# A filler pattern on GpSimd moved from behind each indirect transfer to directly ahead of the next one, with its width by case

**Profiler page.** One profiled execution on the slowest core, in us unless ns is written; L12 is line 12 of the kernel. 1 busy time (PEld: TensorE's weight loads), 2 busy tenths in 40 slices (PEclk: granted clock), 3 DMA queues, 4 the chain that ended last, 5 costly groups with the idle time before them and its releaser, 6 DMA issues.

```text
span 624.3 us, 15747 instructions
## 1 busy us (share of the span) xinstructions
PE 509.0 (82%) x3928; PEld 464.3 (74%) x3928; DVE 393.3 (63%) x1785; ACT 343.4 (55%) x816; POOL 439.2 (70%) x806
## 2 busy tenths in 40 slices
PE   2948899699879999889996089975798978899872
PEld 2637889688879989788884078773798878899771
DVE  5688576522266877987897749888577632122554
ACT  3644464644446886757864077855465564355330
POOL 1487888888877448588588516887788888666543
PEclk9998899999989999999998579987799999899996
DMA  6925847566595544765220553421466675766894
GB/s 190 323 58 181 255 167 216 177 207 248 193 322 189 190 175 144 253 220 186 78 99 30 135 205 139 161 86 39 170 221 210 216 231 191 266 224 226 283 311 137
DMA packets 88021, 117.89 MB, mean 189 GB/s; under 512 B 11848, under 2 KB 60880, under 8 KB 87936
## 3 DMA queue, kind: packets, MB, share of 16 engines
q1 hardware_dynamic: 76208, 96.75, 46.3%
q0 software_dynamic: 9312, 19.16, 8.8%
q10 hardware_dynamic: 2416, 0.99, 0.6%
HBM read 26.57 MB, written 26.19 MB: 84 GB/s over the span
## 4 chain that ended last, share of the span: by engine, by line
PE 34%; POOL 20%; issue 13%; DVE 10%; DMA 10%; SPq 6%; ACT 5%; POOLq 0%; DVEq 0%; ACTq 0%
PE ps_g L718 7%; POOL rows L1549 7%; PE ps_y L732 7%; POOL results L1578 6%; DMA xin<-rows 6%; POOL still L1535 5%; PE ps_h L723 4%; PE ps_u L723 3%; DVE xres L1308 2%; SPq L438 2%; PE w L660 2%; PE ps_x L712 2%; PE w L630 2%; PE w L661 1%; SPq L481 1%
## 5 line engine op out<-in xcount | busy, mean ns | idle before, releaser
L1578 POOL DMA_INDIRECT results<-raw_gu,idx x163 | 161.8, 993 | 85.4 <-ACT raw_gu L941 43.6
L1549 POOL DMA_INDIRECT rows<-zz,s_idx x128 | 128.6, 1005 | 32.1 <-issue 14.1
L732 PE MATMUL ps_y<-dn_t,raw_gu 128*128 x978 | 141.6, 282 | 7.5 <-ACT raw_gu L941 6.3
L718 PE MATMUL ps_g<-x_t,raw_dn 128*128 128x128 f32 x978 | 140.6, 281 | 0.0
L732 PEld LDWEIGHTS ps_y<-dn_t,raw_gu 128*128 128x128 f32 x978 | 125.2, 195 | 14.1 <-issue 13.0
L718 PEld LDWEIGHTS ps_g<-x_t,raw_dn 128*128 128x128 f32 x978 | 125.1, 196 | 3.0 <-issue 2.8
L931 ACT ACTIVATE x_t<-ps_x,bf_c,gf_c 128x128 f32<-128x128 f32 x163 | 75.2, 462 | 63.9 <-PE ps_x L712 63.9
L941 ACT COPY raw_gu<-ps_y 128x128 f32<-128x128 f32 x163 | 42.9, 263 | 115.7 <-PE ps_y L732 115.3
L1535 POOL IOTA still<- 128x200 int32 x291 | 90.3, 310 | 5.8
L935 ACT ACTIVATE sil<-ps_g 128x384 f32<-128x384 f32 x163 | 80.0, 491 | 25.0 <-PE ps_g L718 24.4
L712 PE MATMUL ps_x<-ident,xin 128*128 128x128 f32 x163 | 46.7, 286 | 54.3 <-DMA xin<-rows 52.3
(11 more groups left out here) (167 smaller groups left out, 751.0 us busy)
## 6 DMA issues: line engine op xcount, KB each, us to landing
raw_dn<-gu_t SPq DMA_DIRECT2D x163, 384.0 KB
xin<-rows SPq DMA_DIRECT2D x163, 64.5 KB
yg<-results SPq DMA_DIRECT2D x15, 512.0 KB, 5.2
results<-raw_gu,idx POOLq DMA_INDIRECT x163
rows<-pads SPq DMA_DIRECT2D x40, 64.5 KB
rows<-pads SPq DMA_DIRECT2D x5, 451.5 KB
rows<-zz,s_idx POOLq DMA_INDIRECT x128, 2.3
out<-xres SPq DMA_DIRECT2D x7, 256.0 KB, 3.3
```

The source lines that it names most:

```text
L718: t = pe.matmul(ps_g[k][:, c, :], ws[:, k4, c * P:(c + 1) * P], x_t[:, k, :], start=True, stop=True)
L732: t = pe.matmul(ps_y[:, 0, :], h_t[:, k4, c * P:(c + 1) * P], dn[:, bass.ds(off + c * D, D)], start=(c == 0), stop=(c == FC - 1))
L1549: pool.indirect_dma_start(xs, bass.IndirectOffsetOnAxis(s_idx[n][:, c, k:k + 1], 0), zz[n][:, k, c, :], None).then_inc(scat[n], 16)
L1578: pool.indirect_dma_start(yt, bass.IndirectOffsetOnAxis(idx[:, ky:ky + 1], 0), yb[:, ky, :], None).then_inc(yst[ky], 16)
```

**Starting point.**

| what | value |
|---|---|
| median of 3 runs | 626.36 us (626.11 to 630.98) |
| the profiled execution | 626.24 us, span 624.3 us |
| PE busy | 509.0 us (82%) |
| DVE busy | 393.3 us (63%) |
| ACT busy | 343.4 us (55%) |
| POOL busy | 439.2 us (70%) |
| chain that ended last | PE 34%, POOL 20%, issue 13%, DVE 10%, DMA 10%, SP's queue 6%, ACT 5% |

**Reference program.**

```python
logits = normed @ router_w.T
top_v, top_i = jax.lax.top_k(softmax(logits), 2)
gates = jax.nn.softmax(top_v, axis=-1)
comb = jnp.sum(one_hot(top_i, E) * gates[..., None], axis=1)
for e in range(E):
    out = out + comb[:, e, None] * _swiglu(normed, gate_up_w[e], down_w[e])
out = out + _swiglu(normed, shared_gate_up_w, shared_down_w)
...
x = x + 0.5 * ffn(layernorm(x))
x = x + attn(layernorm(x))      # windows of 128, 32 largest scores kept
x = x + 0.5 * ffn(layernorm(x))
```

**Change tried.** The pattern is written directly ahead of an indirect transfer instead of behind the one before. Where nothing else of those cases lies between two transfers it has 460 columns instead of 200, behind a copy 230, and behind the end of attention there is none; the first transfer has none either. For a block's transfer it stands ahead of the waits for the result and the index, for a step's first transfer behind the wait for the copy of the numbers.

```diff
+PAUSE, PAUSE_BEHIND_COPY = 460, 230
...
-        still = sb("still", [P, 2, 200], I32)
+        still = sb("still", [P, 2, PAUSE], I32)
...
+            columns = 0
+
             def apart_in_time():
 
-                n = next(rests)
-                if n >= 2:
-                    pool.wait_ge(rested, n - 1)
-                pool.iota(still[:, n % 2, :], pattern=[[1, 200]], base=0, channel_multiplier=0).then_inc(rested, 1)
+                nonlocal columns
+                if columns:
+                    n = next(rests)
+                    if n >= 2:
+                        pool.wait_ge(rested, n - 1)
+                    pool.iota(still[:, n % 2, 0:columns], pattern=[[1, columns]], base=0, channel_multiplier=0).then_inc(rested, 1)
+                columns = PAUSE
+
+            def copied():
+
+                nonlocal columns
+                columns = min(columns, PAUSE_BEHIND_COPY)
...
                 pool.wait_ge(ids, R + 1)
                 apart(pool)
+                copied()
...
                     for c in range(2):
+                        apart_in_time()
                         pool.indirect_dma_start(xs, bass.IndirectOffsetOnAxis(s_idx[n][:, c, k:k + 1], 0),
                                                 zz[n][:, k, c, :], None).then_inc(scat[n], 16)
-                        apart_in_time()
                         turn()
...
                 pool.tensor_tensor(xr, xr, rn[:], ALU.add).then_inc(x2_done, 1)
+                columns = 0
                 turn()
...
                     pool.tensor_copy(idx[:, ky:ky + 1], xin[:, k4, D:D + 1].bitcast(I32)).then_inc(idx_cp, 1)
+                    copied()
                 else:
+                    apart_in_time()
                     pool.wait_ge(y_sb, B + 7)
                     pool.wait_ge(idx_cp, B + 5)
                     apart(pool)
                     pool.indirect_dma_start(yt, bass.IndirectOffsetOnAxis(idx[:, ky:ky + 1], 0),
                                             yb[:, ky, :], None).then_inc(yst[ky], 16)
-                    apart_in_time()
```

**After the run.** Slower: a run takes 2.6% more time than it did.

The changed kernel takes 642.11 us against 626.15 us of the kernel before, both as medians of ten runs: a ratio of 1.0265, 95% interval 1.0231 to 1.0299. It is slower by 2.65%, about 16.6 us (0.0265 x 626.15). The profiled execution's span is 641.2 us.

The account below looks back on a forecast made before the run. GpSimd was taken to set the pace where it scatters. Of 35 us added, about 12 us were counted as paid (a little more by stretches), some 3 us given back: 636 us forecast, range 620 to 646 us.

Parts of the forecast that it names:

- GpSimd sets the pace of these stretches: Where GpSimd scatters, as from 508 to 534 us: the chain stays on it, so the pattern is paid in full.
- a transfer's length does not depend on what stands ahead: GpSimd's indirect transfers: each takes 0.98 us, whatever stands ahead of it.
- the lengths: Pattern 0.53 us for 460 columns, 0.34 us for 230; periods about 1.71 us without a copy, 1.65 us with one.
- the share that was paid: Whole kernel: of 35 us more GpSimd time about a third, 12 us, on the path, as 30 of the pattern's 90 us.
- the 2 us spared behind attention's end: Transfers behind attention's end: each spared about 0.25 us, eight times.
- summed by stretches: 3 us in the first scatters, 8 us up to 160 us, 4 us each at 310 to 352 and 484 to 540 us.
- how the placement gives time back: Where a transfer waits for its own copy: pattern inside the 0.67 us gap, period 2.12 to 1.87 us, some 3 us back.
- the earlier copy: Index copied 0.25 us earlier, next load may start earlier; with wider spacing part of the faster case, about 616 us (over 1% faster: 0.22).

**Why the direction was right and the cost too small.**

**What slowed the kernel.** The main cause is the width of 460 columns ahead of the 129 transfers that have no copy in front. There the pattern lasts 528 ns instead of 310, and the period from transfer to transfer goes from 1.49 to 1.70 us. With the widths alone set back to 200 columns the kernel took 616.43 us instead of 642.11. By the ratios to the kernel before, 0.9859 and 1.0265, the widths so cost 25.4 us, and the placement gave 8.8 us back; the difference is the 16.6 us measured. That the 230 columns behind a copy have a small part in it is worked out, not run: the 129 periods without a copy grow by 0.21 us and the 133 with nothing but a copy by 0.03 us over those with 200 columns, 27 and 4 us.

**Right: GpSimd sets the pace of these stretches, and a transfer's length does not depend on what stands ahead.** With no pattern at all the transfers took 978 and 980 ns, against 1005 and 993 before, the kernel 601.14 us, and GpSimd's share of the chain fell from 20% to 3%. With the pattern written to a single partition, which leaves it nearly as long (501 ns), the kernel still took 639.38 us: GpSimd's time is the cost, not its traffic.

**Right: the lengths.** From the patterns of 31 and 200 columns, 0.53 us was estimated for 460 columns and 0.34 us for 230; 0.528 and 0.325 were measured, and the periods came out at 1.70 and 1.64 us for 1.71 and 1.65. The period with a copy was already 1.62 us before, by the median, where the prediction had 1.60: it grew by 0.02 us and not by 0.05.

**Wrong: the share that was paid.** The prediction had 35 us of added GpSimd time (the 2 us spared behind attention's end are not in that sum), took the pattern's 30 us on the chain of its 90 us in all, and let a third, 12 us, count. That was the term mis-sized: about 31 us were added, and 25.4 us of them were paid. The chain follows one of several paths that can be almost equally long. Where it runs over TensorE, GpSimd may be as tight. From 53 to 107 us the chain of before runs mostly over TensorE (PE), with no piece on GpSimd (POOL); it is led by these shares by line:

```profile
by line: PE ps_y L732 15.3%; PE ps_g L718 13.8%; PE ps_h L723 8.1%; DMA xin<-rows 7.8%; PE w L660 6.9%; PE w L661 6.4%; PE ps_u L723 6.2%; PE w L676 6.0%; PE w L630 5.9%; issue 4.7%; SPq L438 3.6%; SPq L496 3.1%; ACT zz L845 3.1%; PE ps_x L
```

Yet in GpSimd's own timeline of that stretch hardly anything was free: apart from the 0.16 to 0.17 us ahead of each transfer it has three gaps of 0.8 us, each behind GpSimd's own copy of the numbers. An extract:

```profile
91.18 0.98 POOL L1578 DMA_INDIRECT results<-raw_gu,idx  x1 [0.17 <-issue]
92.18 0.31 POOL L1535 IOTA still<- 128x200 int32 x1
92.66 0.98 POOL L1578 DMA_INDIRECT results<-raw_gu,idx  x1 [0.17 <-issue]
93.66 0.31 POOL L1535 IOTA still<- 128x200 int32 x1
93.91 0.18 POOL L1573 COPY idx<-xin 128x1 int32<-128x1 int32 x1
94.25 1.00 POOL L1549 DMA_INDIRECT rows<-zz,s_idx  x1 [0.16 <-PE ps_x L712]
```

After the change the same work (53 to 111 us) has the chain on GpSimd:

```profile
by line: issue 21.7%; POOL rows L1562 20.9%; POOL still L1540 19.3%; POOL results L1594 14.7%; POOL idx L1587 3.8%; PE ps_g L719 3.4%; DMA xin<-rows 3.1%; PE w L661 2.7%; PE w L631 2.6%; PE ps_u L724 2.2%; PE ps_x L713 1.9%; PE w L677 1.7%;
```

The prediction also summed by stretches, to 19 us in all, and that was nearer. With the wide patterns only behind the 104th transfer and 200 columns ahead of it, the kernel took 630.63 us: 10.5 us belong to the early part, and the late part costs 14.9 us against 200 columns throughout.

**Wrong: how the placement gives time back.** It was to save some 3 us over a dozen blocks, where a gap of 0.67 us stood between an index copy and the transfer, by putting the pattern inside the gap and bringing the period from 2.12 to 1.87 us. Such gaps stand between 546 and 568 us. The gap was not the copy's. Busy times of that stretch before (PE, PEld, DVE, ACT, POOL, then the granted clock and DMA) have TensorE without a break, and the timeline of after still has 2.12 us:

```profile
546.00:568.00 22.00, 22.00 (x197) 22.00 (x197) 5.54 (x10) 11.28 (x31) 14.26 (x30) 0.99 0.65 230
```

```profile
569.82 0.99 POOL L1594 DMA_INDIRECT results<-raw_gu,idx  x1 [0.66 <-issue]
570.83 0.19 POOL L1587 COPY idx<-xin 128x1 int32<-128x1 int32 x1
570.96 0.33 POOL L1540 IOTA still<- 128x230 int32 x1
571.94 0.98 POOL L1594 DMA_INDIRECT results<-raw_gu,idx  x1 [0.65 <-issue]
```

The transfer waits for its block's result at TensorE's pace. The copy was put down as the releaser, a thing inferred from semaphore events. So the forecast of 3 us back failed, and 8.8 us came back by another way. That the time still fell in the range is in part luck: the cost was 13 us too small and the return 6 us too small, and the two errors partly cancel.

**Unpriced: the earlier copy.** That the index is copied 0.25 us sooner, so that the next load of rows may start sooner, was mentioned without a price. It carries about 5 of the placement's 8.8 us, by intervals that reach 2 to 3 us to either side: with 200 columns and the copy behind the pattern again the kernel took 625.28 us instead of 616.43, 7.9 us by the ratios, and at most 2.9 us of that is another effect, the pattern put back ahead of a step's first transfer and of attention's end. How a copy lies on the path is seen in the chain at one place before, in order of time (start, length, what):

```profile
533.31 0.32 POOL still L1535
533.63 0.14 POOL idx L1573
...
533.92 0.34 SPq L476
...
537.45 4.28 DMA xin<-rows
541.73 0.14 issue
541.87 0.30 PE ps_x L712
542.17 0.73 PE ps_g L718 x6
542.90 1.11 PE ps_u L723 x6
544.00 1.28 PE ps_y L732 x6
```

The pattern delays the copy, the copy delays SyncE's loads, and TensorE waits for the rows. That this is how the gain comes about is argued, not shown. TensorE's waits for rows sum to 45.9 us with 200 columns and 48.0 us with the copy put back, only 2.1 us more; its busy time differs by more, 508.1 against 512.4 us, at a mean granted clock of 0.941 against 0.934. At this very place the copy doesn't explain what came back. Between the 257th and the 265th transfer the changed kernel recovers 3.3 us, and the kernel with 200 columns and the copy behind the pattern recovers 2.7 us there too. Before, this load takes 4.28 us, and the next groups of TensorE 1.11 and 1.28 us; in the kernel with the copy put back it takes 3.18 us, and those groups 0.67 us each. The groups are longer because of the clock: before, TensorE waited 2.17 us for this load, and the granted clock then fell to 0.50, the lower of its two levels (1.2 GHz), as this row has it; with the copy put back TensorE waited 1.40 us and was granted 1.00 (2.4 GHz) from 542 to 546 us.

```profile
543.00:544.00 1.00, 1.00 (x7) 1.00 (x6) 0.00 (x0) 0.42 (x1) 0.00 (x0) 0.50 0.72 226
```

The longer load (1.1 us) and three longer groups (these two and the next but one, 1.15 us; 1.5 us in all) so make up nearly all of the 2.7 us. Why the load is longer before was not settled, nor how the 8.8 us fall on the other places, nor how much of them is the clock.

TensorE's granted clock is lower after the change, 0.92 at 22 to 175 us against 0.95 for the same work before (22 to 167 us), both means between the two levels. TensorE waits more for rows (60.4 us over the whole span, from 52.3), while GpSimd has hardly a gap in that stretch; so this is read as a result of the slower pace. No run tested it alone.

**What to carry to other kernels.**

The share that an instruction has on the chain of waits is no measure of what lengthening it costs. Take the engine's own timeline: where it has no gap but the fixed one, added time is paid nearly in full, here 25.4 of about 31 us, even if the chain shows another engine. Before a wait is credited to the releaser that a row names, see whether another engine is busy without a break at the same period. In a fixed order, put ahead of filler what another engine waits for; here that was worth about 5 us, roughly measured.

**What was not expected of the hardware.**

A transfer that directly follows another has 0.30 to 0.31 us of idle time ahead of it, one behind the pattern 0.17 us. With no pattern the period was 1.27 us, with one of 0.31 us it was 1.49 us: the pattern adds 0.22 us, less than its own length.

The pattern's time goes by its columns and hardly by its partitions: 310 ns for 128x200, 528 ns for 128x460, 501 ns for 1x460.

A transfer's row of 0.98 us is the time that it holds GpSimd, not the data's. In the kernel before, the last of the second step's transfers starts at 45.96 us, and the chain has its data until 48.28 us. The timeline's row and the chain's:

```profile
45.96 0.98 POOL L1549 DMA_INDIRECT rows<-zz,s_idx  x1 [0.17 <-issue]
...
45.96 2.32 DMA rows<-zz,s_idx
```

By the Trainium skill, page "Perfetto Trace Analysis", section "DMA Instruction — SWDGE (GPSIMD)", the profiled end of such an instruction is the end of descriptor generation, not of the data movement. This trace agrees in that the data comes later, 2.32 us after the start against 0.98 us; descriptor generation itself stands in no row here.
